# Local attention: order of context transposes, gathers and FP4 input in a two-layer AdaLN kernel

**Profile.** One profiled execution on the slowest core, in us unless ns is written; L12 is line 12 of the kernel. 1 busy time (PEld: TensorE's weight loads), 2 busy tenths in 40 slices (PEclk: granted clock), 3 DMA queues, 4 the chain that ended last, 5 costly groups with the idle time before them and its releaser, 6 DMA issues. The chain is left out here.

```text
span 1170.2 us, 17172 instructions
## 1 busy us (share of the span) xinstructions
PE 826.7 (71%) x6027; PEld 408.1 (35%) x6027; DVE 816.7 (70%) x2741; ACT 674.6 (58%) x1075; POOL 247.9 (21%) x147
## 2 busy tenths in 40 slices
PE   2755667767765168889899989997775666664574
PEld 1212232323223012222222226555654454543354
DVE  6789999999998343432323324544898788997897
ACT  6584545555446357899999993323664444442331
POOL 3136967576640000000000000001030010101000
PEclk7876998989897579999999999998997777775787
DMA  5000000000002652010000000000000000000000
GB/s 208 0 1 0 1 1 0 1 0 1 0 1 55 100 114 43 1 29 1 1 1 1 2 1 1 1 1 1 2 2 1 3 1 2 2 2 1 1 10 27
DMA packets 14120, 18.11 MB, mean 15 GB/s; under 512 B 1118, under 2 KB 12830, under 8 KB 13774
## 3 DMA queue, kind: packets, MB, share of 16 engines
q1 hardware_dynamic: 14030, 16.97, 6.3%
HBM read 12.47 MB, written 4.49 MB: 14 GB/s over the span
## 5 line engine op out<-in xcount | busy, mean ns | idle before, releaser
L1150 ACT ACTIVATE arena<-ps 128x1024 f32<-128x1024 f32 (+3 forms) x320 | 261.2, 921 | 33.3 <-PE ps L1199 29.3
L811 POOL TENSOR_TENSOR arena<-arena 128x1024 f32<-128x1024 f32 x64 | 152.1, 2377 | 81.8 <-DVE arena L454 61.6
L1199 PE MATMUL ps<-arena 128*32 128x512 f32 (+3 forms) x1280 | 154.2, 554 | 16.1 <-DVE arena L1003 11.9
L454 DVE TENSOR_TENSOR_SCAN arena<-ps,arena 128x512 f32<-128x512 f32 x128 | 155.0, 1252 | 0.5 <-ACT ps L567 0.4
L745 PE MATMUL ps<-arena,pack 128*128 128x512 f32 x256 | 129.6, 630 | 2.7 <-DVE arena L461 2.7
L1178 PE MATMUL ps<-arena 51*128 51x512 bf16 (+3 forms) x640 | 101.9, 359 | 38.4 <-ACT arena L1150 21.1
L1003 DVE TENSOR_TENSOR arena<-arena 128x256 f32<-128x256 f32 x128 | 52.2, 424 | 93.3 <-ACT arena L1150 80.5
L567 ACT ACTIVATE ps<-arena 128x512 f32<-128x512 f32 x128 | 87.0, 689 | 42.0 <-DVE arena L454 41.7
L732 PE MATMUL ps<-arena 96*128 96x512 bf16 x128 | 42.2, 412 | 93.6 <-DVE arena L461 82.2
L553 ACT ACTIVATE arena<-ps 128x512 f32<-128x512 f32 x64 | 38.2, 597 | 79.6 <-PE ps L732 79.6
L1178 PEld LDWEIGHTS ps<-arena 51*128 51x128 bf16 x640 | 25.9, 94 | 161.3 <-ACT arena L1150 140.0
(11 more groups left out here) (300 smaller groups left out, 1590.7 us busy)
## 6 DMA issues: line engine op xcount, KB each, us to landing
arena<-k_parts_dram SPq DMA_DIRECT2D x48, 64.0 KB
arena<-q_parts_dram SPq DMA_DIRECT2D x48, 64.0 KB
pack<-in_pack_dram SPq DMA_DIRECT2D x1, 1600.0 KB, 9.8
q_parts_dram<-arena SPq DMA_DIRECT2D x4, 384.0 KB, 4.5
k_parts_dram<-arena SPq DMA_DIRECT2D x4, 384.0 KB, 10.3
pack<-in_pack_dram SPq DMA_DIRECT2D x1, 1238.5 KB, 12.3
out_dram<-x SPq DMA_DIRECT2D x4, 256.0 KB, 2.3
pack<-in_pack_dram SPq DMA_DIRECT2D x1, 833.5 KB, 4.8
```

Source lines behind the costliest of these rows:

```text
L454: v.tensor_tensor_scan(states[:, it % 2, hf, :], bank(DECAY_BANK + hf), inflow[:, it % 2, hf * TC:(hf + 1) * TC], first, ALU.mult, ALU.add ...
L811: g.tensor_tensor(inflow[:, it % 2, :].rearrange("p (a t) -> p a t", a=2), du[:, :, c * TC:(c + 1) * TC], b_wide[:, it % 2, :].unsqueeze(1 ...
L1150: s.activation(probs[:, k % 4, :, q0:CH], b[:, :, q0:CH], ACT.Exp, scale=HD ** -0.5)\
L1199: i = pe.matmul(ps[32 * hh:32 * hh + VW, ACC_BANK * 512 + q0:(ACC_BANK + 1) * 512], vp[:, kt, at:at + VW], probs[:, (2 * n + hh // 2) % 4, ...
```

**Old kernel.**

- median of 3 runs: 1167.05 us (1163.11 to 1179.84)
- profiled execution, own time: 1172.01 us
- its span: 1170.2 us
- mean granted TensorE clock: 0.869
- busy, share of the span: TensorE matmul 71%, weight load 35%, VectorE 70%, ScalarE 58%, GpSimd 21%

**Reference program.**

```python
# per head h (8 heads of 16 channels), q and v are relu projections of x
kw = q_h[:, idx, :]                                  # 64 tokens of the window
dist = sqrt((((kw - q_h[:, :, None]) ** 2) * metric).sum(-1) + 1e-8)
neg, loc = top_k(-dist, 32)                          # the 32 nearest
infl = exp(-topd); infl = infl / (infl.sum(-1) + 1e-8)
context = einsum('btk,btkd->btd', infl, nv)
context = context + gate * 0.1 * (qhat @ Hm)         # Hebbian term
outs.append(q_h * context)
...
return out_sparse @ decoder                          # then layer norm, FP4 feed-forward
```

**Patch.** Four moves, with the same arithmetic. On TensorE the transposes of group k + 1 stand ahead of the contexts of group k, within a batch. On VectorE the gather of batch b - 2 stands behind the first group's choice of batch b (it stood behind the sums of batch b - 1), and the product with q, of each odd batch, belongs to the gather. Behind the last batch, the order is the statistics of chunk 2, gather 6, FP4 input of chunk 2, gather 7, statistics of chunk 3 (it was gather 6, statistics 2, gather 7, FP4 input 2, statistics 3). In batch 0, the norms are taken behind the second group, not the first.

```diff
--- before.py
+++ after.py
@@ -1590,7 +1590,9 @@
                             removed[i % 4] = counts["taken"]
                         if n == 12 and g < 3:
                             fold(g + 1)
-                    if b == 0 and g == 0:
+                    if g == 0 and b >= 2:
+                        gather(v, chain, b - 2)
+                    if b == 0 and g == 1:
                         v.wait_ge(sem("q_norm_ready"), NCH)
                         norms = ps[:, NORM_BANK * 512:NORM_BANK * 512 + T]
                         v.tensor_scalar(ctx_T[:, :], norms, 0.01, None, ALU.max).then_inc(sem("q_norm_held"), 1)
@@ -1613,19 +1615,14 @@
                     v.wait_ge(sem("weights_ready"), b)
                 v.reciprocal(w_inv[:, :], w_sum[:, :]).then_inc(sem("sums_ready"), 1)
                 window_out(v, chain, b)
-            for b in range(NBT, NBT + 2):
-                window_out(v, chain, b)
+            gather(v, chain, NBT - 2)
+            fp4_input(v, chain, NCH - 2)
+            gather(v, chain, NBT - 1)
+            window_out(v, chain, NBT + 1)
 
         def window_out(v, chain, b):
 
-
             c = (b - 4) // 2
-            if 1 <= b <= NBT:
-                gather(v, chain, b - 1)
-            if b % 2 == 0 and 0 <= c + 1 < NCH:
-                part = ctx_T[:, (c + 1) * CH:(c + 2) * CH]
-                v.tensor_tensor(part, part, q_T[:, PAD + (c + 1) * CH:PAD + (c + 2) * CH], ALU.mult)\
-                    .then_inc(sem("sparse_ready"), 1)
             if b % 2 == 0 and 0 <= c < NCH:
                 fp4_input(v, chain, c)
             c = (b - 3) // 2
@@ -1671,6 +1668,11 @@
                 v.scalar_tensor_tensor(dst, src[:, :, j, :], w("parity", j, j + 1), dst, ALU.mult, ALU.add)\
                     .then_inc(sem("contexts_used"), 1)
                 v.wait_ge(sem("contexts_used"), 2 * b + j + 1)
+            c = b // 2
+            if b % 2 == 1:
+                part = ctx_T[:, c * CH:(c + 1) * CH]
+                v.tensor_tensor(part, part, q_T[:, PAD + c * CH:PAD + (c + 1) * CH], ALU.mult)\
+                    .then_inc(sem("sparse_ready"), 1)
 
         def window_scalar(s, chain):
             s.wait_ge(sem("pack4_loaded"), 16)
@@ -1843,6 +1845,26 @@
                     i = pe.matmul(bank(6 + c % 2, C, j * C), ctx_T[:, at:at + P], w("decoder"), start=True, stop=True)
                 i.then_inc(sem("decoded"), 1)
 
+            def turn_weights(k):
+
+                if k >= 2:
+                    pe.wait_ge(sem("w_T_ready"), k - 1)
+                for i in range(4):
+                    m = pe.transpose(bank(2 + k % 2, P, i * P)[0:WK, :], weight[k // 4 % 2][:, 4 * (k % 4) + i, :], ident)
+                m.then_inc(sem("weights_turned"), 1)
+
+            def contexts(k):
+
+                b, g = k // 4, k % 4
+                pe.wait_ge(sem("w_T_ready"), k + 1)
+                for bl in range(2):
+                    for p in range(4):
+                        at = (2 * bl + p // 2) * P + (p % 2) * 64
+                        m = pe.matmul(bank(4 + b % 2, 64, (2 * g + bl) * 64)[32 * p:32 * p + 32, :],
+                                      v_win[0:WK, 2 * k + bl, 32 * p:32 * p + 32], w_T[0:WK, k % 2, at:at + 64],
+                                      start=True, stop=True)
+                m.then_inc(sem("contexts_made"), 1)
+
             distances(0)
             pe.wait_ge(sem("v_copied"), FIRST_VALUES)
             for c in range(NCH):
@@ -1861,22 +1883,11 @@
                 pe.wait_ge(sem("weights_ready"), b + 1)
                 if b >= 2:
                     pe.wait_ge(sem("contexts_used"), 2 * (b - 1))
-                for g in range(4):
-                    k = 4 * b + g
-                    if k >= 2:
-                        pe.wait_ge(sem("w_T_ready"), k - 1)
-                    for i in range(4):
-                        m = pe.transpose(bank(2 + k % 2, P, i * P)[0:WK, :], weight[b % 2][:, 4 * g + i, :], ident)
-                    m.then_inc(sem("weights_turned"), 1)
-                    pe.wait_ge(sem("w_T_ready"), k + 1)
-                    for bl in range(2):
-                        for p in range(4):
-                            tile = 2 * bl + p // 2
-                            at = tile * P + (p % 2) * 64
-                            m = pe.matmul(bank(4 + b % 2, 64, (2 * g + bl) * 64)[32 * p:32 * p + 32, :],
-                                          v_win[0:WK, 2 * k + bl, 32 * p:32 * p + 32], w_T[0:WK, k % 2, at:at + 64],
-                                          start=True, stop=True)
-                    m.then_inc(sem("contexts_made"), 1)
+                turn_weights(4 * b)
+                for k in range(4 * b, 4 * b + 4):
+                    if k + 1 < 4 * b + 4:
+                        turn_weights(k + 1)
+                    contexts(k)
                 if b >= 2 and b % 2 == 0:
                     decode(b // 2 - 1)
                 if b + 2 < NBT:
```

**Predicted.** VectorE was taken to set the pace in the local attention, with TensorE holding the early batches. From 1167 us, 5 at the tail and 10 inside the batches came off, giving 1152 us, range 1141 to 1162 in 8 cases of 10.

**After the run.** The kernel now needs 0.68% less time.

The changed kernel takes 1162.76 us (median of 20 runs, 1156.42 to 1167.08); the kernel before, measured again beside it, takes 1170.84 us (20 runs, 1161.68 to 1179.84). The ratio is 0.9932, 95% interval 0.9913 to 0.995: about 8 us faster, within 2%. The profiled execution of the changed kernel has a span of 1163.3 us; mean granted TensorE clock 0.868 (0.869 before).

A forecast was written before the change was run, and what follows sets the result against it.

The forecast's parts named there:

- Behind the last batch: Tail: chunk 2's FP4 input fills the last gather's 7.5 us wait; decode (2.1 us) and rstd (about 1) count against; net 5 us.
- Contexts of batches 0 to 2: TensorE's early batches: transposes in front make contexts 2 us quicker per batch, bringing distances of batches 2, 3 and 4 forward.
- From batch 5 on VectorE is the bound and its small waits vanish: Local attention, later batches: VectorE sets the pace, so its small waits vanish, as part of the 10 us inside the batches.
- The norms, taken one group later in batch 0: Batch 0 on VectorE: the 4.3 us norm wait goes, but VectorE, arriving earlier, mostly waits longer for TensorE's distances.
- the term inside the batches: Local attention before the tail: 10 us won of VectorE's 22.3 us of waits.

**Why the prediction was partly wrong.**

The forecast was 15 us less than 1167, from two terms: 5 us behind the last of the eight batches of the local attention and 10 us inside the batches. Measured were 8 us less (ratio 0.9932), in two like terms of the profile: 4.1 us behind the last batch and 3.2 us inside the batches. A gain below 2% came as forecast; the range (1141 to 1162) missed the median of 1162.76 by 0.8 us. Of the 10.8 us between 1152 and 1162.76, about 7 are gain that did not come, and 3.8 are that the kernel before took 1170.84 us in 20 runs and not the 1167.05 of 3 runs from which the sum started.

What was won came from the last gather's wait, filled with the FP4 input, and from contexts that TensorE finishes 3.1 us sooner in each batch. What is missing went to GpSimd: VectorE's instructions that no longer wait are blocked by GpSimd's scaling of the weights, and in batch 0 by its products for the Hebbian term, and last longer.

- **Behind the last batch: right.** The claim was that the FP4 input of a chunk (512 tokens), about 8 us, fits into the 7.5 us wait for the last contexts, and that about 2 us come back as the wait for the last decode and 1 us as the wait for rstd, the layer norm's inverse standard deviation. The stage from the last sums to the feed-forward's first product fell from 34.50 to 30.39 us. The filled wait was 7.54 us; back came 2.17 us for the decode, only 0.29 us for rstd, because a gather now stands in between, and 1.01 us that the sum did not have, an addition to x that GpSimd blocks (below): 4.07 us net. With this move alone the kernel before got to a ratio of 0.9947 (0.9913 to 0.9981), and the stage to 30.34 us.

- **Contexts of batches 0 to 2: right in mechanism, too small in size.** The claim was 2 us a batch from weight transposes that run ahead of the contexts of the group before, in three batches; it was 3.1 us, since the time of a group fell from 2.36 to 1.61 us. That brings the distances of batches 2, 3 and 4 forward, and VectorE was waiting for them. With TensorE's old order put back into the changed kernel, waits for distances grew from 9.6 to 16.8 us, the batches took 249.98 us instead of 241.88, and the ratio went to 1.0011 (0.9982 to 1.0039): all that the change gains inside the batches hangs on this.

- **"From batch 5 on VectorE is the bound and its small waits vanish": this step failed.** It was to bring the rest of the 10 us, about 4. The waits vanished, 3.42 us of them, but the time did not: from the inverse sums of batch 4 to those of batch 7 the kernel before took 97.06 us and the changed one 98.71. I took a wait of VectorE that is removed for time won, and put at nothing what GpSimd's scaling then does to VectorE's instructions. GpSimd's scaling of the weights (2.75 us) starts at the moment when VectorE's sums are done, so the gather wait of about 2.3 us lay just over it. Without the wait, VectorE goes straight into an instruction that stands still until GpSimd's ends: an addition to x takes 2.80 us and not 0.69 (1.79 behind batches 5 and 7, where it was blocked in part before), four centrings 3.51 and not 1.11. Over all batches of the profile VectorE's wait fell by 13.7 us and the same instructions became 11.1 us longer; VectorE's busy time in the whole span rose from 816.7 to 829.1 us.

- **The main cause of the missing gain is thus this blocking, and runs show it.** With GpSimd's scaling cut from 2.75 to 0.23 us (weights left unnormalised) the changed kernel took 1150.47 us, ratio 0.9818 (0.9765 to 0.987), and the long instructions were short again; the same cut in the kernel before brought only 0.9977 (0.9948 to 1.0006). By the profiles the change is worth 13.9 us without the scaling in its way and 7.1 with it, and from batch 5 on it then wins 4.9 us (91.66 against 96.52), near the 4 that were forecast. With the full computation, moving two of the blocked steps about 6 us later, behind the scaling, made the batches 4.5 us shorter by the profile (1157.27 us, 0.9879, 0.9838 to 0.9921).

- **The norms, taken one group later in batch 0: right that this would bring little, for half the reason.** VectorE waited 4.27 us there for TensorE's norms of q. I held that VectorE, 4.3 us earlier, would only wait longer for distances. It was not even earlier: the 4.27 us wait came back as one tile sum of 4.59 us, blocked by one of GpSimd's two products for the Hebbian term, and batch 0 was done 0.6 us sooner. With the norms taken behind the first group again the ratio was 0.9931 (0.9897 to 0.9965), that of the changed kernel.

The Trainium skill has the rule that I left out, in SBUF — State Buffer, section "Who interferes with whom": a VectorE instruction with two SBUF inputs contends with a GpSimd instruction that reads SBUF, tensor_scalar can too in its 2-port modes, and the one that comes second blocks fully until the first has ended. This case's traces agree: the addition (x and h in SBUF) ended 0.54 us after the scaling, the last of the centrings 0.6 us after it, the tile sum 0.1 us after the Hebbian product; VectorE's max and match_replace, with one tensor input, kept their 0.22 and 0.21 us under the Hebbian products of the changed kernel.

What stays open is how much of the term inside the batches the medians contain. Its 3.2 us compare two profiles of unlike clock: from 849.7 to 853.2 us TensorE's granted clock was 1.00 in the kernel before and 0.51 in the changed one (last section). Between profiles that agree in this the batches are 6.1 us shorter, both times: 241.88 us against the 247.99 of the kernel with the new order behind the last batch alone, whose batches are those of before (both low), and 238.97 us with the norms put back against 245.07 before (both high). With the 4.1 us behind the last batch that makes 10.2 us; the two profiles as they stand make 7.3, and the medians differ by 8.1. How often the unprofiled runs have which clock is not known. The 8.1 us that hang on TensorE's order and the 4.5 and 8.1 us of the two kernels that took the scaling out of the way are differences from the changed kernel between profiles that all have the low clock there.

**What to carry to other kernels.**

Before counting a wait as gain, lay the other engine's timeline beside it: a wait of VectorE that lies over a GpSimd instruction may be covering a block, and then removing it only makes the next VectorE instruction longer. A busy time that rises with the same number of instructions is the sign. While such a GpSimd instruction runs, let VectorE do what was not blocked here (the max and match_replace of the next choice, or the gather of contexts, which reads PSUM and one SBUF tensor and kept its 1.00 us under the scaling), and leave the additions and scalings of SBUF tensors until after it.

**What was not expected of the hardware.**

TensorE's granted clock moves the distances of batch 2 by about 2 us from one profile to the next. In all kernels TensorE stands idle for 5.4 to 5.7 us in the distances of batch 1, and the clock is at the lower of its two levels (1.2 GHz, 0.5) when it resumes. How long it stays there differs. Windows of TensorE from 849.7 to 853.2 us in the kernel before, then in the changed one (busy times of PE, PEld, DVE, ACT and POOL, then the granted clock; 1.00 is the higher level, 2.4 GHz):

```profile
849.70:853.20 3.50, 3.50 (x94) 2.98 (x87) 3.50 (x29) 0.88 (x3) 3.42 (x2) 1.00 0.02 5
```

```profile
849.70:853.20 3.50, 3.50 (x51) 2.99 (x41) 3.41 (x6) 0.87 (x2) 3.42 (x2) 0.51 0.02 5
```

In the changed kernel the work behind this stretch starts 1.8 us later (854.89 against 853.05 us). Four profiles with the norms taken behind the second group, idle for 5.64 or 5.65 us, had the long low stretch; of four with the norms behind the first group, idle for 5.45 us, three had the short one and one the long one. Counted from the first choice of batch 0, the same 3.5 us had a granted clock of 1.00 in the other two profiles with the short stretch and of 0.53 to 0.67 in the other four. So the moved hold is not shown to be the cause, and what decides when the clock rises is left open.
